# Attention with W_V and W_O kept apart, 64-column values, and one reciprocal operation a head

**Profile.** How to read it: one execution, slowest core, us unless ns; L and a number is a source line. 1 busy time by engine, 2 the same in 40 slices (tenths; PEclk the granted TensorE clock), 3 DMA queues, 4 the chain that set the end, 5 groups by cost and what they waited for, 6 DMA issues and landing times. The chain is left out here.

```text
span 1084.2 us, 27176 instructions
## 1 busy us (share of the span) xinstructions
PE 991.3 (91%) x6744; PEld 923.9 (85%) x6744; DVE 880.6 (81%) x2560; ACT 818.4 (75%) x2060; POOL 538.1 (50%) x834
## 2 busy tenths in 40 slices
PE   4599999999999999999999999999989976989980
PEld 3379999999999999999999999999878876988980
DVE  5878998989989989989899899899875735766775
ACT  2478888888888888888888888888864426976870
POOL 4234444444444444444444544445423575778880
PEclk9699999999999999999999999999996768999995
DMA  8164544554445545445544445554341129897736
GB/s 181 58 176 120 140 141 120 145 163 126 132 135 134 151 123 160 121 117 165 145 124 131 138 131 147 149 138 124 83 157 53 33 74 261 258 303 247 229 103 233
DMA packets 121566, 159.01 MB, mean 147 GB/s; under 512 B 19835, under 2 KB 75022, under 8 KB 121520
## 3 DMA queue, kind: packets, MB, share of 16 engines
q1 hardware_dynamic: 113712, 147.91, 48.1%
q0 software_dynamic: 4544, 8.47, 2.2%
q10 hardware_dynamic: 3264, 2.10, 0.7%
HBM read 46.26 MB, written 39.13 MB: 79 GB/s over the span
## 5 line engine op out<-in xcount | busy, mean ns | idle before, releaser
L628 POOL TENSOR_SCALAR probs<-probs,inv_sum 128x512 f32<-128x512 f32 (+3 forms) x512 | 266.4, 533 | 394.6 <-DVE inv_sum L751 394.6
L708 ACT ACTIVATE probs<-probs,neg_max 128x512 f32<-128x512 f32 (+3 forms) x512 | 285.2, 567 | 5.1 <-DVE neg_max L766 3.4
L747 DVE TENSOR_TENSOR pt_lo<-ps_probsT,pt_hi 128x896 fp32r<-128x896 f32 (+1 forms) x256 | 208.0, 823 | 63.2 <-ACT pt_hi L687 59.7
L766 DVE CUSTOM_DVE_ANT_0 probs<-ps_scores,mask 128x512 f32<-128x512 f32 (+3 forms) x512 | 238.3, 484 | 12.2 <-PE ps_scores L840 5.8
L687 ACT ACTIVATE pt_hi<-ps_probsT 128x896 fp32r<-128x896 f32 (+1 forms) x256 | 166.7, 703 | 104.6 <-PE ps_probsT L862 104.6
L92 PE MATMUL ps_out<-pt_hi,v_hi 128*128 128x256 f32 (+2 forms) x512 | 166.6, 325 | 2.3 <-DVE pt_lo L747 2.2
L93 PE MATMUL ps_out<-pt_lo,v_hi 128*128 128x256 f32 (+2 forms) x512 | 165.9, 324 | 0.0
L94 PE MATMUL ps_out<-pt_hi,v_lo 128*128 128x256 f32 (+2 forms) x512 | 165.8, 324 | 0.0
L839 PE MATMUL ps_scores<-k_twice,q_both 128*128 128x256 f32 (+2 forms) x512 | 162.9, 329 | 1.8 <-DMA k_pad<-k_lo 1.3
L862 PE MATMUL ps_probsT<-ident,probs 128*128 128x128 f32 x1280 | 160.8, 272 | 0.5 <-POOL probs L628 0.5
L840 PE MATMUL ps_scores<-k_pad,q_both 128*128 128x256 f32 (+2 forms) x512 | 160.6, 324 | 0.0
(11 more groups left out here) (204 smaller groups left out, 2268.3 us busy)
## 6 DMA issues: line engine op xcount, KB each, us to landing
k_twice<-k_hi SPq DMA_DIRECT2D x256, 128.0 KB, 2.4
hT<-split_weights SPq DMA_DIRECT2D x39, 512.0 KB
slots<-empty_records SPq DMA_DIRECT2D x32, 520.0 KB, 3.2
w_in<-aw SPq DMA_DIRECT2D x64, 256.0 KB, 2.4
k_pad<-k_lo SPq DMA_DIRECT2D x128, 128.0 KB, 2.4
split_weights<-weight_split SPq DMA_DIRECT2D x32, 256.0 KB, 2.5
tile_in<-slots SPq DMA_DIRECT2D x39, 130.0 KB, 4.2
h_in<-hT SPq DMA_DIRECT2D x8, 512.0 KB, 3.0
```

Of the source, the lines that this page charges most:

```text
L628: nc.gpsimd.tensor_scalar(probs[u][:, at], probs[u][:, at], inv_sum[:, u, k:k + 1], 1.0, ALU.mult, ALU.mult).then_inc(normed, 1)
L708: nc.scalar.activation(probs[u][:, s_cols(qt)], probs[u][:, s_cols(qt)], ACT.Exp, bias=neg_max[:, u, k:k + 1], scale=-1.0, accum_out=row_s ...
L747: nc.vector.tensor_tensor(pt_lo[:, a:b], ps_pt[:, a:b], f32(pt_hi[:, a:b]), ALU.subtract).then_inc(pt_lo_done, 1)
L766: nc.vector.tensor_tensor_reduce(probs[u][:, s_cols(qt)], ps_s[k % 2][:, 0:WIDTH[qt]], mask[:, S - WIDTH[qt]:S], -SM_SCALE, HUGE, ALU.add, ...
```

**Old kernel.**

- time, median of 3 (range): 1083.57 us (1083.08 to 1083.92)
- profiled execution: its time, its span: 1085.94 us, 1084.2 us
- busy: TensorE, VectorE, ScalarE, GpSimd: 991.3, 880.6, 818.4, 538.1 us
- TensorE busy from 30 to 60 us, granted clock: 15.06 us, 0.69
- TensorE busy from 60 to 200 us, granted clock: 139.49 us, 0.99
- TensorE busy from 800 to 1084 us, granted clock: 227.71 us, 0.85
- mean DMA rate over the span: 147 GB/s

**Task.**

```python
# x: (8, 512, 128); W_K, W_Q, W_V: (16, 64, 128); W_O: (128, 1024)
h = layernorm(x) * (1 + ca) + sa
k, q, v = (einsum('ihd,bpd->biph', W, h) for W in (W_K, W_Q, W_V))
scores = einsum('biph,biqh->biqp', k, q)
attn = softmax(causal(scores) / 8)
z = einsum('biph,biqp->biqh', v, attn)
x = x + ga * einsum('df,bqf->bqd', W_O, z_flat)
h = layernorm(x) * (1 + cb) + sb
x = x + gb * experts_top2_of_8(h)
```

**Patch.** Values keep the 64 columns of W_V, high and low part side by side, for four heads at once (`make_v`, once a turn). `attend` writes a head's own result into `ps_z`, with the 64 high and 64 low columns as one stationary operand, in two passes. ScalarE copies it to `z_rows`, GpSimd splits it (`split_z`), a DMA copies half of the high part (`mix`), and `project` multiplies a turn's four heads by W_O one turn later; VectorE adds the result to `acc`. The split W_Q, W_K and W_O go to DRAM in the prologue and are loaded turn by turn. A head's four row sums are inverted in one operation.

```diff
 # prologue
-            sp.dma_start(f32(keep[f"w_in{s}"][:]), f32(aw[:, s, 0:4]))
+            sp.dma_start(f32(keep[f"w_in{s}"][:]), f32(qk_split[:, s]))
+        sp.dma_start(dram["qk_split"]..., qk_split...).then_inc(split_stored, 16)
+        for u in range(2):
+            for part_of, half, block_of in ((0, 0, 0), (0, 0, 1), (0, 1, 0), (1, 1, 1)):
+                sp.dma_start(heads[half * DH:(half + 1) * DH, :, ...], wo_split...).then_inc(split_stored, 16)
+        sp.wait_ge(split_stored, 9 * 16)
-            for g in range(GROUPS):   # W_O transposed, then W_V times W_O, head by head
-                for h in range(4):
-                    last = nc.tensor.matmul(bank[GROUPS + g][:, h * D:(h + 1) * D], wv[:, 4 * g + h, :], woT[:, 4 * g + h, :], ...)
+                    last = nc.tensor.transpose(bank[6 + g][:, k * D:(k + 1) * D], wo[:, at], ident[:])
 # GpSimd
-            def normalise(u, n, half):
-                for k in (2 * half, 2 * half + 1):
-                    wait_apart(pool, inverted, n * 2 + (half + 1))
+            def normalise(u, n):
+                for k in range(NT):
+                    wait_apart(pool, inverted, n + 1)
-            def add_turn(i):
-                nc.gpsimd.tensor_tensor(here, turn_out[:], here, ALU.add)
+            def split_z(i, h):
+                wait_apart(pool, z_copied, i * HEADS + (h + 1))
+                ...
+                nc.gpsimd.tensor_copy(z_hi[:, h, :], z_rows[h % 2][:]).then_inc(z_hi_done, 1)
+                wait_apart(pool, z_hi_done, i * HEADS + (h + 1))
+                nc.gpsimd.tensor_tensor(z_mix[rows_of(0), h, :], z_rows[h % 2][rows_of(0), :],
+                                        f32(z_hi[rows_of(0), h, :]), ALU.subtract).then_inc(z_lo_done, 1)
 # GpSimd, each head of a turn
-                            normalise(1 - u, n - 1, 1)
-                        normalise(u, n, 0)
-                        if (s, u) == (0, 1) and not first:
-                            add_turn(i - 1)
+                            normalise(1 - u, n - 1)
+                        if (s, u) == (1, 1):
+                            split_z(i, 0)
+                        if s == 0 and not first:
+                            split_z(i - 1, 2 + u)
+                        if (s, u) == (1, 1):
+                            split_z(i, 1)
 # ScalarE
-            def copy_out(i):          # once a turn
-                nc.scalar.activation(turn_out[:], ps_out[:], ACT.Copy).then_inc(out_copied, 1)
+            def copy_z(m, u):         # once a head
+                act.wait_ge(attended, m + 1)
+                wait(act, z_lo_done, m - 1)
+                nc.scalar.activation(z_rows[u][:], ps_z[:], ACT.Copy).then_inc(z_copied, 1)
 # VectorE
-            def invert(u, n, half):
-                vec.wait_ge(exped, n * NT + (2 * half + 2))
-                nc.vector.reciprocal(inv_sum[:, u, 2 * half:2 * half + 2], row_sum[:, u, 2 * half:2 * half + 2])
+            def invert(u, n):
+                vec.wait_ge(exped, n * NT + NT)
+                nc.vector.reciprocal(inv_sum[:, u, :], row_sum[:, u, :]).then_inc(inverted, 1)
+            def add_turn(i):
+                nc.vector.tensor_tensor(acc_of(i), proj(0), acc_of(i), ALU.add).then_inc(summed, 1)
                         mask_tile(0)
                         if not skip:
-                            invert(1 - u, n - 1, 1)
+                            invert(1 - u, n - 1)
                         mask_tile(1)
-                        ...                       # make_lo: k and q, or v, of the next pair
-                        invert(u, n, 0)
+                        ...                       # v_lo / k_lo and q_lo / the same / add_turn
                         mask_tile(2)
                         mask_tile(3)
 # TensorE
+            def project(i, bank):
+                pe.wait_ge(wo_staged, i * 16 + 16)
+                for h in range(HEADS):
+                    nc.tensor.matmul(bank, wo_in[:, h, 0, :], z_hi[:, h, :], start=(h == 0), stop=False)
+                    last = nc.tensor.matmul(bank, wo_in[:, h, 1, :], z_mix[:, h, :], start=False, stop=(h == HEADS - 1))
             def attend(...):
-                    done = product(nc, ps_out[:, q0:S], v_hi[s][:, j, u, :], v_lo[s][:, j, u, :],
-                                   pt_hi[:, at:at + cols], pt_lo[:, at:at + cols], ...)
+                    nc.tensor.matmul(ps_z[:, q0:S], v, pt_hi[:, at:at + cols], ...)
+                    done = nc.tensor.matmul(ps_z[:, q0:S], v, pt_lo[:, at:at + cols], ...)
 # TensorE, each head of a turn; before, the transposes of the second head stood ahead of scores 2 and 3
-                        if early:
-                            turn_probs(1 - u, n - 1)
                         make_scores(s, u, n, 2, i)
                         make_scores(s, u, n, 3, i)
+                            turn_probs(1 - u, n - 1)
-                                    make_qk(...) after the first head of a pair, make_v(...) after the second
+                        # (0,0): make_qk(1, i, ...); (0,1): make_qk(0, i + 1, ...); (1,0): project(i - 1); (1,1): make_v(i + 1)
 # behind the last turn
+            pe.wait_ge(last_z_mix, 2)
+            project(LAST, ps_s[0][:])
```

More of the change, by code:

```diff
@@ L398, in _ @@
             pe.wait_ge(w_loaded, 4 * 16)
[L399 removed]
+            for kind, w in enumerate((wk, wq, wv)):
                 for g in range(2):
@@ L404, in _ @@
             pe.wait_ge(mod_step, 1)
-            for g in range(GROUPS):
-                for h in range(4):
[L407 to L415, removed]
+            for g in range(2):
+                for k in range(4):
+                    at = slice((4 * g + k) * P, (4 * g + k + 1) * P)
+                    last = nc.tensor.transpose(bank[6 + g][:, k * D:(k + 1) * D], wo[:, at], ident[:])
                 last.then_inc(weights_done, 1)
@@ L494, in attention @@
         k_pad = [sb(f"k_pad{s}", [P, 2, S], F32R) for s in range(2)]
-        v_hi, v_lo = ([sb(f"v_{v}{s}", [P, NT, 2, P], F32R) for s in range(2)] for v in ("hi", "lo"))
+        values = [sb(f"values{q}", [P, NT * HEADS, 2, DH], F32R) for q in range(2)]
         probs = [sb(f"probs{u}", [P, S_COLS]) for u in range(2)]
@@ L498, in attention @@
         pt_hi, pt_lo = (sb(f"pt_{v}", [P, PT_COLS], F32R) for v in ("hi", "lo"))
-        turn_out = sb("turn_out", [P, S])
+        z_rows = [sb(f"z_rows{u}", [P, S]) for u in range(2)]
+        z_hi, z_mix = (sb(n, [P, HEADS, S], F32R) for n in ("z_hi", "z_mix"))
+        wo_in = sb("wo_in", [P, HEADS, 2, D], F32R)
         ps_s = [pb(f"ps_scores{i}", 512) for i in range(2)]
@@ L519, in attention, with v_bank, v_part @@
         block = part.enter_context(nc.Block())
+        LAST = TURNS - 1
         def loop(engine, turn):
[L523 to L531, removed]
+            turn(0, 0, first=True)
+            with engine.Fori(0, (TURNS - 2) // 2) as j:
+                turn(j * 2 + 1, 1)
+                turn(j * 2 + 2, 0)
+            turn(LAST, LAST % 2, last=True)
         def proj(k):
             return ps_proj[:, k * 512:(k + 1) * 512]
[L537 to L543, removed]
+        def v_bank(k):
+            return proj(1 - k)
+        def v_part(q, k, lo):
+            n = NT * HEADS // 2
+            return values[q][:, k * n:(k + 1) * n, lo, :]
         def rows_of(u):
@@ L590, in store_piece, with turn @@
                              f32(piece_split[:].rearrange("p k v c -> p k (v c)"))).then_inc(piece_stored, 16)
+            def turn(i, b=None, first=False, last=False):
+                if b is not None:
+                    load_sequence(b, i)
+                if not first:
+                    store_piece(i - 1)
+                    load_piece(i)
+                    fill(i)
+                    mix(i - 1, 0)
+                double_keys(i * 2 + 1, 1)
+                if not last:
+                    load_qk(i * 2 + 3, 1)
+                if not first:
+                    mix(i - 1, 2)
+                if not last:
+                    double_keys(i * 2 + 2, 0)
+                    load_qk(i * 2 + 4, 0)
+                if not first:
+                    load_wo(i)
             double_keys(0, 0)
+            load_qk(2, 0)
+            load_wo(0)
             records = keep["empty"][:].rearrange("p j c -> p (j c)").unsqueeze(1)
@@ L596, in _ @@
             load_piece(0)
[L597 to L607, removed]
+            turn(0, first=True)
+            with sp.Fori(1, SEQ_TURNS - 1) as i:
                 turn(i)
-            with sp.Fori(1, B) as b:
-                turn(b * SEQ_TURNS, b)
-                with sp.Fori(1, SEQ_TURNS) as j:
+            turn(SEQ_TURNS - 1, 1)
+            with sp.Fori(1, B - 1) as b:
+                with sp.Fori(0, SEQ_TURNS - 1) as j:
                     turn(b * SEQ_TURNS + j)
-            double_keys(2 * TURNS - 1, 1)
+                turn(b * SEQ_TURNS + (SEQ_TURNS - 1), b + 1)
+            with sp.Fori(0, SEQ_TURNS - 1) as j:
```

(186 more changed lines are left out.)

145 lines of the change are left out of this document (75 added, 70 removed).

**Predicted.** TensorE, busy 200.0 of 200 us, was taken to bound attention. Turns 1.0 us shorter save 31 us over 32 turns, last projection and hand-over add 3, prologue even: 1083.6 - 31 + 3 = 1056 us, range 1034 to 1084.

**Effect.** Run time went up by 3.2%.

| | before | after |
|---|---|---|
| time, median (range) | 1083.74 us (1083.08 to 1085.74) | 1119.71 us (1117.18 to 1120.37) |
| ratio to before, 95% interval | | 1.0324 (1.0303 to 1.0346) |
| span of the profiled execution | 1084.2 us | 1118.5 us |
| prologue, up to the first scores | 55.6 us | 63.2 us |
| from there to the last head's first scores (127 heads) | 727.1 us | 741.7 us |

The kernel became 3.2% slower. The four stretches are read from the timeline by the starts of TensorE's instructions. They add up: 7.6 + 14.6 + 11.0 + 1.1 = 34.3 us, the difference of the spans. A turn took 22.90 us before and takes 23.36 us now (a stretch divided by 127, times four).

A forecast was written before the change was run, and what follows sets the result against it.

The forecast's parts named there:

- TensorE's own work: In attention, attend loses 2.5 us a turn, make_v 1.4, project adds 1.85: net 2.1 less, 20.8 us a turn.
- The loop: Transposes, pt_hi, last exponentials, reciprocal, normalisations, next transposes: 5.2 to 5.3 us a head, about TensorE's new 5.2.
- GpSimd's two splits in the fourth head: Two split_z of about 2 us each follow the normalisations and make the next head's late by nearly 1 us.
- The forecast's way to the slower side: GpSimd's split_z in the loop in three heads of four: turns 23.2 us, kernel 1096; chance of slower 0.15.
- The other engines: Per turn: VectorE about 1.3 us less, ScalarE at 20.2 us, GpSimd about 7 us more on 10.7, under 18.
- The prologue: Before attention: loses 32 small matmuls but must store 4 MB of split weights, taken as even.
- The hand-over: After the last turn: the last projection and the longer hand-over add about 3 us.

**Why the prediction was wrong.**

The forecast was 1056 us (1034 to 1084); the kernel takes 1119.7 us against 1083.7 before, 3.2% more.

**The main cause.** The four normalisations of a head now wait for one reciprocal that stands behind VectorE's first mask of the next head, and that mask waits for TensorE's next scores. From those scores to the last transpose this chain takes 4.22 us in the head shown by the trace, 4.1 to 4.4 in all. TensorE's own work over the same stretch fell from 4.25 to 3.60 us, so the 0.65 us a head that `attend` (the product of probabilities and values) saved returned as a wait in the transposes (1.01 us before, 1.51 to 1.66 after). Three heads of four stayed at 5.7 us on average, and the head with the W_O projection grew to 6.2 us. Moving that one reciprocal ahead of the mask, and nothing else, brought the changed kernel to 1092.2 us; two reciprocals as before brought it to 1091.1 us. That is 28 of the 36 us lost. Of the 34.3 us between the two profiles 14.6 are in the turns, 7.6 in the prologue and 11.0 in the hand-over; either edit gives back more than the turns had lost, since they then take less than the 22.90 us of before (22.50 and 22.42).

**TensorE's own work: right.** The forecast said that `attend` would lose 2.5 us a turn, the values 1.4, and the projection add 1.85, for 20.8 us. Measured were 2.6, 1.5 and 1.95 us. With two reciprocals and most of the split of z left out the transposes took 1.01 us in every head, a turn 21.5 us and the kernel 1055.3 us.

**The loop: found, but drawn through the wrong engines. This is the step that failed.** The forecast named a loop of "transposes, `pt_hi`, last exponentials, reciprocal, normalisations, next transposes" and estimated it "at 5.2 to 5.3 us a head". It had put the reciprocal at the end of ScalarE's exponentials. In the program's order it stands behind `mask_tile(0)`, and so the loop runs through TensorE's projection and next scores: 4.22 + 1.5 = 5.7 us, and 6.2 us with W_O. The error shows most in the head behind the projection, where the exponentials had ended at 407.27 us and the reciprocal started at 408.58; in the other three heads it started 0.3 to 0.4 us behind them. A turn was forecast at 21.9 us and took 23.36: 1.46 us times 32 turns is 47 of the 64 us by which the forecast missed. The loop as drawn was also put too short: with the one reciprocal moved ahead of the mask, right behind the exponentials, a turn still took 22.50 us and not 21.9. There the first mask waits for the exponentials of the head before, and scores 2 and 3 wait about 0.3 us for it in three heads of four.

**GpSimd's two splits in the fourth head: named, but hidden at first.** The forecast had them delay the next head by nearly 1 us. In the changed kernel the longer chain hides most of that: with the split cut to 8 of 512 columns alone the kernel took 1110.9 us, only 8.8 less (8.5 in the turns; in the hand-over it gained what clearing the tiles cost in the prologue). Once there were two reciprocals again, the transposes of the next head stood at 2.06 us on average instead of 1.01, and leaving the split out as well was worth 36 us more. With the one reciprocal ahead of the mask they stood at 1.39 us, so the delay was 1.05 or 0.4 us by the arrangement around it. The forecast's way to the slower side had given a similar turn (23.2 us) for another reason, the split of z in the loop in three heads of four; with the split cut to 8 columns the turn was still 23.09 us, so its work was not in the loop there.

**The other engines: right that none is full.** VectorE, ScalarE and GpSimd were busy 167, 177 and 142 of 200 us. With two reciprocals and most of the split left out, when turns ran fastest, ScalarE came to 188. The subtraction of 64 x 512 takes 1.29 us on GpSimd and the like one for the queries, which reads PSUM, 0.69 us on VectorE, a ratio of 1.9. The Trainium skill's GPSIMD Engine Reference, section 3.1, measures 1.96 for a `tensor_tensor` add of 2,048 elements, and the trace comes near it at 512.

**The prologue: mis-sized.** The forecast took it as even; it grew by 7.6 us. SyncE's queue spent 14.4 us on issuing the eight stores of W_O with rows of 512 bytes, and the first sequence's load was issued behind them. With two stores of the same bytes in long rows the queue needed 2.0 us, the first scores came at 56.3 us and the kernel took 1111.6 us, so the number of bytes was not what held it. The number of stores, the short rows and the rate (185 GB/s against 404 between 42 and 45 us) all changed together, and which of them did it is open.

**The hand-over: mis-sized, and its parts are not tested.** Three us were forecast, 11 us came. Three things show in the trace, and none of them was tried alone. The last projection runs at half clock, eight matmuls 0.43 us apart in place of 0.23, behind a copy, a second copy and a subtraction that all follow the last `attend`. GpSimd's layer-norm step waits behind four normalisations: its input was ready at 811.43 us, and it started at 815.77. And the granted clock in the hand-over is 0.50 to 0.72 from 812 us on, behind a pause of TensorE of 3 us, where it was 1.00 through the whole hand-over before the change (there it fell to 0.52 at 816 us, in the second stage). With the one reciprocal alone put into the kernel before, the hand-over stayed at 16.9 us; that kernel keeps the layer-norm step ahead of the last head's normalisations. Two stretches of four us after the change, then one before it (PE, PEld, DVE, ACT, POOL; clock, DMA share, GB/s):

```profile
816.00:820.00 4.00, 0.68 (x4) 0.71 (x5) 2.34 (x4) 0.05 (x1) 2.68 (x3) 0.50 0.34 98
...
828.00:832.00 4.00, 3.68 (x8) 2.40 (x8) 2.00 (x6) 0.27 (x1) 0.06 (x1) 0.50 0.00 0
```

```profile
796.00:800.00 4.00, 2.72 (x15) 2.10 (x16) 3.23 (x7) 1.75 (x3) 1.03 (x18) 1.00 0.00 0
```

The first shows TensorE nearly idle, the second the last projection at half clock. What the first waits for stands in GpSimd's order (timeline): the normalisations, then the layer-norm step, whose result VectorE needs to scale the rows that TensorE transposes from 819.32 us.

```profile
813.76 2.05 POOL L663 TENSOR_SCALAR probs<-probs,inv_sum 128x512 f32<-128x512 f32 x4 [1.14 <-DVE inv_sum L814]
815.77 1.02 POOL L178 TENSOR_TENSOR ln_rstd<-ln_var,ln_power 128x4 f32<-128x4 f32 x1
...
816.83 2.34 DVE L186 TENSOR_SCALAR ln_rows<-x_rows,ln_mean,ln_rstd 128x128 f32<-128x128 f32 x4 [3.25 <-POOL ln_rstd L178]
```

How the 11 us divide among these parts was not tried.

**What to carry to other kernels.**

A cheap operation takes its price from where it stands in its engine's order: write down, for each loop of one iteration, every instruction that the fixed orders of the engines put between producer and consumer, also those that have nothing to do with the data. Before cutting work on a full engine, measure how long the chains beside it are from the same start; here one was 4.22 us beside 4.25 us of work, and so the first 0.65 us that were cut bought next to nothing. When two limits stand that close behind each other, undoing each alone gives less than the whole (28.6 us for the reciprocals and 8.8 us for the split of z, against 64.4 us for both).

**What the runs showed of the hardware.**

Behind a store of 2 MB, SyncE's queue took 0.7 to 2.6 us to issue each of eight stores of 256 KB in rows of 512 bytes, and 0.7 and 1.3 us for two stores of 1 MB in long rows. A pause of TensorE can be missing from its matmul rows (0.5 us of idle time in 400) and stand on its weight loads (31.0 us), so the distance between starts is the safer reading.
